# Mixture attention of a gated block: the first query tile's softmax and value product are issued without the second tile's, which are issued between the output products

## Chip, cores and metric

One Trainium2 chip, 8 cores. Every core runs the same program on another batch element's rows as its own (the inputs are rolled by the core's number), and the cores exchange nothing inside the kernel. The metric is the device time of the slowest core in microseconds (us); lower is better.

## What is computed

The block has four stages on x of shape (8, 256, 256): a linear cross mix, a quantised gated feed-forward, a cross attention, and a mixture layer. The change lies in the attention of the last stage, the mixture of attention, which each core computes for its own 256 rows:

```python
def _moa(x, gate_w, q_w, q_b, k_w, k_b, v_w, v_b, o_w, o_b, rel_table):
    gates = _topk_gates(x @ gate_w, KA)                     # 2 of 8 experts a row
    q = (jnp.einsum('bsd,edh->bseh', x, q_w) + q_b) * HD ** (-0.5)
    k = x @ k_w + k_b
    v = x @ v_w + v_b
    scores = jnp.einsum('bqeh,bkh->beqk', q, k)
    rel_s = jnp.einsum('bqeh,rh->beqr', q, rel_table)
    ...
    scores = scores + jnp.take_along_axis(rel_s, rel_idx[None, None], axis=-1)
    p = jax.nn.softmax(scores, axis=-1)
    ctx = jnp.einsum('beqk,bkh->bqeh', p, v)
    out = jnp.einsum('bqeh,ehd,bqe->bqd', ctx, o_w, gates)
    return out + jnp.einsum('bqe,ed->bqd', gates, o_b)
```

A normalisation and a mixture of 16 feed-forward experts (`_moe_ffn`) follow on the result.

## The kernel before

The kernel is written engine by engine: each engine has its own instruction list in program order, and semaphores (names beginning with m_, e_, n_) are the only tie between lists. An instruction that waits holds back all that stands behind it on its engine. PE is the matrix engine, DVE the vector engine, ACT the scalar engine, POOL the general one; SP only issues transfers.

A core's 256 query rows are two tiles of 128, t = 0 and t = 1, and each row has two chosen experts, j = 0 and j = 1. All of this part loops over t and j.

- The relative position term is skewed by a trip through device memory: `skew_out` writes it and `skew_in` reads it back, tile 0 on SP's queue and tile 1 on ACT's. The read raises `m_rin[t]`.
- DVE, lines 989 to 993: for each tile two score sums (custom instruction, one per j) that add the skewed term to the scores in PSUM and leave the row's extreme, then raise `m_nmax`.
- ACT, line 1309: the exponential of each (t, j), raises `m_exp`. Between them and the copies stands `first_weight_high(1)` (line 1302), a rounding copy of a weight for the experts.
- DVE, lines 995 to 1003: the row's reciprocal (L998), its product with the gate (L1000), and two scalings of 128x256 (L1003), which raise `m_p`.
- PE, line 1756 (`probabilities_turn`): four transposes of a tile's probabilities into PSUM; ACT copies them to pmT (L1314); PE, line 1762 (`attend`): the product with the values, two matmuls, raises `m_pv`.
- DVE, lines 1014 and 1016: the context of the tile is spread over the 8 experts by masks, in groups of experts, `CTX_GROUPS`: 2, 3 and 3 for tile 0, and 4 and 4 for tile 1. Each group is a multiply and a predicated copy and raises `m_cE`.
- PE, line 1775: the output products, one matmul per expert and tile (16 in all, 128x256). The trace has two records for each fp32 matmul.
- DVE then adds (L1025), takes the row statistics, POOL the power -1/2 (L396), and the experts' hidden products start at L1799.

POOL meanwhile splits weights into a high and a low part. Two of its instructions lie here: L509, a subtraction of 128x1024 with both inputs in SBUF, after ACT's `first_weight_high(0)`; and L513, the same for another weight, which waits for `m_cE` at 1, that is, for the first context group. DVE's own `w1_low(1)` (L974) is such a subtraction as well.

`warm(n, bank)` (L1356) is n matmuls on constants that keep PE busy; nothing reads their result.

```python
CTX_GROUPS = (((0, 2), (2, 5), (5, 8)), ((0, 4), (4, 8)))
...
            pool.wait_ge(m_cE, 1)
            pool.wait_ge(e_hi, 3)
            nc.gpsimd.tensor_tensor(w2l[:, 8:12], w2[:, 8:12], w2h[:, 8:12].bitcast(F32), ALU.subtract).then_inc(e_low, 1)
```

Of the kernel before, what the change touches and what calls it, by code (L numbers as in the profile page):

```python
# [16 lines left out]
U16 = mybir.dt.uint16  # L17
I16 = mybir.dt.int16
U32 = mybir.dt.uint32
ALU = mybir.AluOpType  # L20
# [3 lines left out]
P = 128  # L24
# [4 lines left out]
TB = S // P  # L29
# [6 lines left out]
CTX_GROUPS = (((0, 2), (2, 5), (5, 8)), ((0, 4), (4, 8)))  # L36
# [20 lines left out]
def gated_block_kernel(nc, a, out):  # L57
    with ExitStack() as ctx:
# [133 lines left out]
        mask = tail(EA, 2, S, dt=BF16)  # L192
# [56 lines left out]
        def bank(n):  # L249
            return ps[:, n, :]  # L250
# [279 lines left out]
        def _(dve):  # L530
            n_dv = [0]

            def then(ins):

                n_dv[0] += 1
                ins.then_inc(dv, 1)

            def after():

                dve.wait_ge(dv, n_dv[0])  # L540
# [431 lines left out]
            def w1_low(k):  # L972
                dve.wait_ge(e_hi, EF // 4 + k + 1)
                nc.vector.tensor_tensor(w1l[:, k, SECOND_HALF], w1[:, k, SECOND_HALF], w1h[:, k, SECOND_HALF].bitcast(F32), ALU.subtract)\  # L974
                    .then_inc(e_low, 1)
# [9 lines left out]
            nc.vector.tensor_tensor(val, ps[:, 0, 0:2 * HD].rearrange("p (k h) -> p k h", k=2),  # L985
                                    vb[:].unsqueeze(1).to_broadcast([P, 2, HD]), ALU.add).then_inc(m_v, 1)

            for t in range(TB):
                dve.wait_ge(m_smm, t + 1)
                dve.wait_ge(e_split, 2 * KD + 2 + t + 1)  # L990
                dve.wait_ge(m_rin[t], 16)
                for j in range(2):
                    nc.vector.tensor_tensor_reduce(pm[:, j, t, :], bank2(1 + t)[:, j, :], B[:, j, t, :], -float(HD) ** -0.5, 3.0e38,
                                                   ALU.add, ALU.min, mnm[:, 2 * t + j:2 * t + j + 1]).then_inc(m_nmax, 1)
            for t in range(TB):
                both = slice(2 * t, 2 * t + 2)
                dve.wait_ge(m_exp, 2 * t + 2)
                then(nc.vector.reciprocal(mrz[:, both], mz[:, both]))  # L998
                after()
                then(nc.vector.tensor_tensor(mrz[:, both], mrz[:, both], gj[:, t, :], ALU.mult))  # L1000
                after()
                for j in range(2):
                    nc.vector.tensor_scalar(pm[:, j, t, :], pm[:, j, t, :], mrz[:, 2 * t + j:2 * t + j + 1], None, ALU.mult)\  # L1003
                        .then_inc(m_p, 1)
            w1_low(1)

            for t in range(TB):
                dve.wait_ge(m_pv, t + 1)
                c = ps[:, (3, 0)[t], 0:2 * P].rearrange("p (j q) -> p j q", j=2)
                q = slice(t * P, (t + 1) * P)  # L1010
                for first, last in CTX_GROUPS[t]:
                    e = slice(first, last)
                    shape = [P, last - first, P]
                    then(nc.vector.tensor_tensor(ctxE[:, e, q], mask[:, e, 0, q], c[:, 0, :].unsqueeze(1).to_broadcast(shape), ALU.mult))
                    after()
                    nc.vector.copy_predicated(ctxE[:, e, q], mask[:, e, 1, q].bitcast(U16),
                                              c[:, 1, :].unsqueeze(1).to_broadcast(shape)).then_inc(m_cE, 1)


            for t in range(TB):  # L1020
# [44 lines left out]
        def _(act):  # L1065
# [235 lines left out]
            def first_weight_high(k):  # L1301
                nc.scalar.copy(w1h[:, k, SECOND_HALF], w1[:, k, SECOND_HALF]).then_inc(e_hi, 1)

            first_weight_high(0)
            for t in range(TB):
                for j in range(2):
                    n = 2 * t + j
                    act.wait_ge(m_nmax, n + 1)
                    nc.scalar.activation(pm[:, j, t, :], pm[:, j, t, :], ACT.Exp, scale=-1.0, bias=mnm[:, n:n + 1],
                                         accum_out=mz[:, n:n + 1]).then_inc(m_exp, 1)  # L1310
            first_weight_high(1)
            for t in range(TB):
                act.wait_ge(m_pturn, t + 1)
                nc.scalar.copy(pmT[:, :, :, t * P:(t + 1) * P], bank(6 + t).rearrange("p (k j q) -> p k j q", k=TB, j=2)).then_inc(m_pT, 1)  # L1314


            for t in range(TB):
# [19 lines left out]
        def _(pe):  # L1337
# [15 lines left out]
            def warm(n, bank_):  # L1353

                for _ in range(n):
                    mm(ps[:, bank_, 0:P], ident[:], ones[:], start=True, stop=True, skip_group_check=True)  # L1356
# [388 lines left out]
            pe.wait_ge(m_exp, 1)  # L1745
            warm(2, 6)
            pe.wait_ge(m_exp, 2)
            warm(2, 6)
            pe.wait_ge(m_p, 1)
            warm(1, 6)  # L1750

# [12 lines left out]
                ins.then_inc(m_pv, 1)  # L1764

            probabilities_turn(0)
            probabilities_turn(1)
            pe.wait_ge(m_v, 1)
            attend(0)
            attend(1)  # L1770
            for t in range(TB):
                for n, (first, last) in enumerate(CTX_GROUPS[t]):
                    pe.wait_ge(m_cE, t * len(CTX_GROUPS[0]) + n + 1)
                    for e in range(first, last):
                        ins = mm(ps[:, 4 + t, 0:D], ctxE[:, e, t * P:(t + 1) * P], ow[:, e, :], start=False, stop=(e == EA - 1),
                                 skip_group_check=True)
                ins.then_inc(m_omm, 1)
# [106 lines left out]
```

## Time and profile before

| | us |
|---|---|
| median of 3 runs | 228.02 (227.08 to 228.68) |
| profiled execution | 228.42 |
| its cores' spans | 222.5 to 226.3 |
| the page's core (core 1) | 225.8 |

Busy on the page's core: PE 202.7 us (90%), DVE 185.2 (82%), ACT 140.0 (62%), POOL 125.0 (55%).

In a row of the timeline the first number is the start in us from the span's start, the second the time until the last instruction of the row ends; "x2" means that two instructions are in it; in brackets is the idle time of the engine just before and what ended it. Instructions of one engine can overlap a little at their ends. Where a row begins with a line number it is a group: least, median and greatest duration in ns, then first and last start.

### The profile page before, as it was taken

The numbers are of one execution on the slowest core, as the hardware profiler recorded it, in microseconds if no ns is written. First come the engines' busy times: TensorE is split into PE (matmuls) and PEld (weight loads), VectorE is DVE, ScalarE is ACT, GpSimd is POOL, SyncE is SP. The second block draws the span as 40 slices with busy tenths as digits, with TensorE's granted clock in tenths as the row PEclk, the third lists the DMA queues.
The fourth block names the chain that finished last, engine by engine and source line by source line (L and its number), as shares of the span: only waits on it lengthen the run. The fifth ranks groups of instructions, "written<-read, shape, count | busy, mean of one in ns | idle before, by whom it ended". The sixth has DMA issues, their size and how long they took to land.

```text
span 225.8 us, 3494 instructions; the slowest of 8 cores (222.5 to 226.3 us)
## 1 busy us (share of the span) xinstructions
PE 202.7 (90%) x1212; PEld 175.8 (78%) x1212; DVE 185.2 (82%) x400; ACT 140.0 (62%) x260; POOL 125.0 (55%) x137
## 2 busy tenths in 40 slices
PE   2789999989999999999999249998998989999993
PEld 2679869967788787888888149887897867899993
DVE  0378989999999757799999989868788679787765
ACT  2046858458668646999999599666253470076550
POOL 6136857600058002999995599372399634564551
PEclk9999997999999999999999956999999999999998
DMA  4797484000000003000005999000000500000001
GB/s 113 212 349 274 151 265 126 3 0 0 0 0 4 0 0 96 0 0 0 0 3 192 337 280 308 0 3 0 1 3 0 134 5 3 0 0 4 0 0 46
DMA packets 7248, 16.44 MB, mean 73 GB/s; under 512 B 2296, under 2 KB 4928, under 8 KB 6720
## 3 DMA queue, kind: packets, MB, share of 16 engines
q1 hardware_dynamic: 6384, 15.83, 22.1%
q10 hardware_dynamic: 848, 0.40, 0.7%
q8 instruction: 9, 0.15, 0.3%
q14 instruction: 7, 0.06, 0.1%
HBM read 15.18 MB, written 1.05 MB: 72 GB/s over the span
## 4 chain that ended last, share of the span: by engine, by line
PE 37%; DVE 35%; ACT 12%; DMA 7%; issue 6%; POOL 1%; DVEq 0%; SPq 0%; POOLq 0%
PE ps L1343 13%; DVE gbuf L777 5%; PE ps L1379 5%; DMA ubuf<-in_L_xattn_WT 4%; DVE amx L704 4%; ACT ps L1236 3%; DVE amx L760 3%; PE ps L1615 2%; DVE sigbuf L771 2%; DVE amc L650 2%; PE ps L1799 2%; PE ps L1804 2%; PE ps L1800 2%; ACT sigbuf L1208 2%; ACT gbuf L1212 2%
## 5 line engine op out<-in xcount | busy, mean ns | idle before, releaser
L1356 PE MATMUL ps<-ones,ident 128*128 128x128 f32 x268 | 41.8, 317 | 12.4 <-DVE amx L823 6.0
L1356 PEld LDWEIGHTS ps<-ones,ident 128*128 128x128 f32 x268 | 39.0, 227 | 14.2 <-DVE amx L823 6.5
L1343 PE MATMUL ps<-xqh,wTh 128*128 128x512 f32 x94 | 37.5, 399 | 0.0
L1343 PE MATMUL ps<-xql,wTh 128*128 128x512 f32 x94 | 36.7, 390 | 0.0
L1343 PE MATMUL ps<-xqh,wTl 128*128 128x512 f32 x94 | 36.6, 389 | 0.0
L453 POOL TENSOR_SCALAR gbuf<-gbuf,sg 128x512 f32<-128x512 f32 x20 | 23.4, 1196 | 16.2 <-DVE gbuf L782 16.2
L1343 PEld LDWEIGHTS ps<-xql,wTh 128*128 128x128 f32 x94 | 17.6, 188 | 3.7
L1343 PEld LDWEIGHTS ps<-xqh,wTl 128*128 128x128 f32 x94 | 17.7, 188 | 3.4
L1343 PEld LDWEIGHTS ps<-xqh,wTh 128*128 128x128 f32 x94 | 17.7, 188 | 3.4
L1145 ACT COPY gbuf<-ps 128x512 f32<-128x512 f32 x24 | 13.9, 589 | 8.9 <-PE ps L1343 8.9
L704 DVE TENSOR_REDUCE amx<-gbuf 128x1 f32<-128x512 f32 x24 | 15.2, 679 | 4.4 <-ACT gbuf L1145 4.4
L1060 DVE SCALAR_TENSOR_TENSOR ubuf<-ps,ubuf 128x256 f32<-128x256 f32 x32 | 13.6, 479 | 5.1 <-PE ps L1343 5.1
L526 POOL TENSOR_TENSOR hidl<-ubuf,hidh 128x256 fp32r<-128x256 f32 x16 | 11.8, 739 | 10.8 <-ACT ubuf L1331 10.8
L410 POOL TENSOR_TENSOR ubuf<-ubuf,wabs 128x1536 f32<-128x1536 f32 x1 | 4.1, 4070 | 21.3 <-ACT ubuf L1091 21.3
L460 POOL TENSOR_SCALAR ubuf<-ubuf,cup 128x1536 f32<-128x1536 f32 (+2 forms) x9 | 12.4, 1402 | 5.6 <-DVE cup L804 5.6
L1379 PE MATMUL ps<-gbuf,ubuf 128*128 128x256 f32 x64 | 14.9, 384 | 0.4 <-DVE gbuf L590 0.4
L777 DVE CUSTOM_DVE_ANT_0 gbuf<-gbuf,sigbuf 128x2048 f32<-128x2048 f32 x6 | 14.3, 2382 | 0.7 <-ACT gbuf L1212 0.7
L760 DVE TENSOR_REDUCE amx<-ubuf 128x1 f32<-128x1024 f32 x12 | 14.5, 1206 | 0.0
L823 DVE CUSTOM_DVE_ANT_0 ubuf<-ps,ubuf 128x1536 f32<-128x1536 int16 (+2 forms) x9 | 13.9, 1576 | 0.6 <-ACT ps L1236 0.6
L396 POOL TENSOR_TENSOR rs<-ve,neghalf 128x4 f32<-128x4 f32 (+2 forms) x8 | 8.6, 1069 | 9.6 <-DVE ve L574 9.3
L1236 ACT ACTIVATE ps<-gbuf,magic,cup 128x1536 f32<-128x1536 f32 (+1 forms) x8 | 12.6, 1580 | 1.8 <-DVE amx L823 1.0
L1379 PEld LDWEIGHTS ps<-gbuf,ubuf 128*128 128x128 f32 x64 | 11.8, 190 | 2.5 <-DVE gbuf L590 0.6
(342 smaller groups left out, 538.8 us busy)
## 6 DMA issues: line engine op xcount, KB each, us to landing
xwbuf<-in_L_ffn_ff_w SPq DMA_DIRECT2D x2, 2048.0 KB, 17.7
x<-in_x SPq DMA_DIRECT2D x4, 512.0 KB, 11.5
ubuf<-in_ctxT SPq DMA_DIRECT2D x2, 1024.0 KB, 14.6
xwbuf<-in_L_ffn_q_w SPq DMA_DIRECT2D x1, 1024.0 KB, 5.5
xwbuf<-in_L_ffn_o_w SPq DMA_DIRECT2D x1, 1024.0 KB, 8.0
gbuf<-in_L_ffn_w_gate SPq DMA_DIRECT2D x1, 768.0 KB, 16.6
ubuf<-in_L_ffn_w_up SPq DMA_DIRECT2D x1, 768.0 KB, 4.8
ubuf<-in_L_ffn_w_down SPq DMA_DIRECT2D x1, 768.0 KB, 6.5
```

Source lines behind the costliest of these rows:

```text
L453: nc.gpsimd.tensor_scalar(piece, piece, sg[:, 1:2], MAGIC, ALU.mult, ALU.add).then_inc(g_rnd, 1)
L460: nc.gpsimd.tensor_scalar(ubuf[:, first:last], ubuf[:, first:last], cup[:, 0:1], MAGIC, ALU.mult, ALU.add)\
L704: nc.vector.tensor_reduce(amx[:, n:n + 1], g[:, m, CH * j:CH * j + CH], AX.X, ALU.max, apply_absolute_value=True)\
L760: nc.vector.tensor_reduce(amx[:, 24 + n:25 + n], u[:, 2 * h:2 * h + 2, CH * j:CH * j + CH], AX.XY, ALU.max)\
L777: nc.vector.tensor_tensor_reduce(g[:, m, :], g[:, m, :], low16(sig[:, m % 2, :], U16), 1.0, 0.0, ALU.mult, ALU.max, amx[:, 40 + m:41 + m]) ...
L823: nc.vector.tensor_tensor_reduce(ubuf[:, first:last], low_half(product_rounded(n), I16), low_half(ubuf[:, first:last], I16), 1.0, 0.0, ALU ...
L1060: ins = nc.vector.scalar_tensor_tensor(acc[:, t, :], expert_out(e, t), nG[:, t, e:e + 1], acc[:, t, :], ALU.mult, ALU.add)
L1145: nc.scalar.copy(g[:, m, CH * j:CH * j + CH], bank(2 + n % 6)).then_inc(g_ev, 1)
L1236: nc.scalar.activation(product_rounded(n), gbuf[:, first:last], ACT.Identity, scale=cup[:, 1:2], bias=magic[:])\
L1343: ins = mm(out_, w[w_], v[v_], start=start and n == 0, stop=stop and n == 2, skip_group_check=True)
L1356: mm(ps[:, bank_, 0:P], ident[:], ones[:], start=True, stop=True, skip_group_check=True)
L1379: ins = mm(bank2(2 + b % 3)[:, t, :], xT[:, k, c0:c0 + P], w0s[:, k, :], start=(k == 0), stop=(k == KD - 1), skip_group_check=True)
```

## The change

On DVE, tile 0's score sums are followed by its own probabilities, and then by tile 1's sums; tile 1's probabilities stand behind tile 0's first context group. On ACT, tile 0's exponentials, the weight's rounding and the copy of tile 0's turned probabilities stand before tile 1's exponentials. On PE, tile 1's transposes stand between tile 0's first and second group of output products, and tile 1's value product between the second and the third. Of the constant matmuls one stands fewer behind `m_exp`, one more before the first value product, and two more behind it. No arithmetic is added or taken away. POOL's and SP's lists are the same.

```diff
--- before.py
+++ after.py
@@ -985,14 +985,17 @@
             nc.vector.tensor_tensor(val, ps[:, 0, 0:2 * HD].rearrange("p (k h) -> p k h", k=2),
                                     vb[:].unsqueeze(1).to_broadcast([P, 2, HD]), ALU.add).then_inc(m_v, 1)
 
-            for t in range(TB):
+            def score_sum(t):
+
                 dve.wait_ge(m_smm, t + 1)
                 dve.wait_ge(e_split, 2 * KD + 2 + t + 1)
                 dve.wait_ge(m_rin[t], 16)
                 for j in range(2):
                     nc.vector.tensor_tensor_reduce(pm[:, j, t, :], bank2(1 + t)[:, j, :], B[:, j, t, :], -float(HD) ** -0.5, 3.0e38,
                                                    ALU.add, ALU.min, mnm[:, 2 * t + j:2 * t + j + 1]).then_inc(m_nmax, 1)
-            for t in range(TB):
+
+            def probabilities(t):
+
                 both = slice(2 * t, 2 * t + 2)
                 dve.wait_ge(m_exp, 2 * t + 2)
                 then(nc.vector.reciprocal(mrz[:, both], mz[:, both]))
@@ -1002,19 +1005,30 @@
                 for j in range(2):
                     nc.vector.tensor_scalar(pm[:, j, t, :], pm[:, j, t, :], mrz[:, 2 * t + j:2 * t + j + 1], None, ALU.mult)\
                         .then_inc(m_p, 1)
-            w1_low(1)
-
-            for t in range(TB):
+
+            def context_group(t, n):
+
                 dve.wait_ge(m_pv, t + 1)
                 c = ps[:, (3, 0)[t], 0:2 * P].rearrange("p (j q) -> p j q", j=2)
                 q = slice(t * P, (t + 1) * P)
-                for first, last in CTX_GROUPS[t]:
-                    e = slice(first, last)
-                    shape = [P, last - first, P]
-                    then(nc.vector.tensor_tensor(ctxE[:, e, q], mask[:, e, 0, q], c[:, 0, :].unsqueeze(1).to_broadcast(shape), ALU.mult))
-                    after()
-                    nc.vector.copy_predicated(ctxE[:, e, q], mask[:, e, 1, q].bitcast(U16),
-                                              c[:, 1, :].unsqueeze(1).to_broadcast(shape)).then_inc(m_cE, 1)
+                first, last = CTX_GROUPS[t][n]
+                e = slice(first, last)
+                shape = [P, last - first, P]
+                then(nc.vector.tensor_tensor(ctxE[:, e, q], mask[:, e, 0, q], c[:, 0, :].unsqueeze(1).to_broadcast(shape), ALU.mult))
+                after()
+                nc.vector.copy_predicated(ctxE[:, e, q], mask[:, e, 1, q].bitcast(U16),
+                                          c[:, 1, :].unsqueeze(1).to_broadcast(shape)).then_inc(m_cE, 1)
+
+            score_sum(0)
+            probabilities(0)
+            score_sum(1)
+            w1_low(1)
+            context_group(0, 0)
+            probabilities(1)
+            context_group(0, 1)
+            context_group(0, 2)
+            context_group(1, 0)
+            context_group(1, 1)
 
 
             for t in range(TB):
@@ -1302,16 +1316,24 @@
                 nc.scalar.copy(w1h[:, k, SECOND_HALF], w1[:, k, SECOND_HALF]).then_inc(e_hi, 1)
 
             first_weight_high(0)
-            for t in range(TB):
+            def exponentials(t):
+
                 for j in range(2):
                     n = 2 * t + j
                     act.wait_ge(m_nmax, n + 1)
                     nc.scalar.activation(pm[:, j, t, :], pm[:, j, t, :], ACT.Exp, scale=-1.0, bias=mnm[:, n:n + 1],
                                          accum_out=mz[:, n:n + 1]).then_inc(m_exp, 1)
-            first_weight_high(1)
-            for t in range(TB):
+
+            def probabilities_turned(t):
+
                 act.wait_ge(m_pturn, t + 1)
                 nc.scalar.copy(pmT[:, :, :, t * P:(t + 1) * P], bank(6 + t).rearrange("p (k j q) -> p k j q", k=TB, j=2)).then_inc(m_pT, 1)
+
+            exponentials(0)
+            first_weight_high(1)
+            probabilities_turned(0)
+            exponentials(1)
+            probabilities_turned(1)
 
 
             for t in range(TB):
@@ -1745,7 +1767,7 @@
             pe.wait_ge(m_exp, 1)
             warm(2, 6)
             pe.wait_ge(m_exp, 2)
-            warm(2, 6)
+            warm(1, 6)
             pe.wait_ge(m_p, 1)
             warm(1, 6)
 
@@ -1764,12 +1786,16 @@
                 ins.then_inc(m_pv, 1)
 
             probabilities_turn(0)
-            probabilities_turn(1)
             pe.wait_ge(m_v, 1)
+            warm(1, 7)
             attend(0)
-            attend(1)
+            warm(2, 7)
             for t in range(TB):
                 for n, (first, last) in enumerate(CTX_GROUPS[t]):
+                    if t == 0 and n == 1:
+                        probabilities_turn(1)
+                    if t == 0 and n == 2:
+                        attend(1)
                     pe.wait_ge(m_cE, t * len(CTX_GROUPS[0]) + n + 1)
                     for e in range(first, last):
                         ins = mm(ps[:, 4 + t, 0:D], ctxE[:, e, t * P:(t + 1) * P], ow[:, e, :], start=False, stop=(e == EA - 1),
```

The order on DVE, at the same twelve places of its list: in the kernel before, from the last read-out of tile 1's second score sum. L998 to L1003 are the probabilities (reciprocal, gate product, two scalings), L974 is `w1_low(1)`, L1014 and L1016 the first context group.

```order
L993 ISA gbuf 128x1
L998 RECIPROCAL gbuf<-gbuf 128x2 [waits m_exp]
L1000 TENSOR_TENSOR gbuf<-gbuf 128x2 [waits dv]
L1003 TENSOR_SCALAR gbuf<-gbuf 128x256 [waits dv]
L1003 TENSOR_SCALAR gbuf<-gbuf 128x256
L998 RECIPROCAL gbuf<-gbuf 128x2 [waits m_exp]
L1000 TENSOR_TENSOR gbuf<-gbuf 128x2 [waits dv]
L1003 TENSOR_SCALAR gbuf<-gbuf 128x256 [waits dv]
L1003 TENSOR_SCALAR gbuf<-gbuf 128x256
L974 TENSOR_TENSOR w1l_61<-xwbuf,w1h_63 128x1024 [waits e_hi]
L1014 TENSOR_TENSOR ubuf<-gbuf,ps 128x2x128 [waits m_pv]
L1016 COPY_PREDICATED ubuf<-gbuf,ps 128x2x128 [waits dv]
```

And in the changed kernel, where the same instructions have the lines L994 (sums), L1001, L1003 and L1006 (probabilities) and L1017 and L1019 (context):

```order
L1006 TENSOR_SCALAR gbuf<-gbuf 128x256
L994 ISA gbuf<-ps,gbuf 128x256 [waits m_rin1,e_split,m_smm]
L994 ISA gbuf 128x1
L994 ISA gbuf<-ps,gbuf 128x256
L994 ISA gbuf 128x1
L974 TENSOR_TENSOR w1l_61<-xwbuf,w1h_63 128x1024 [waits e_hi]
L1017 TENSOR_TENSOR ubuf<-gbuf,ps 128x2x128 [waits m_pv]
L1019 COPY_PREDICATED ubuf<-gbuf,ps 128x2x128 [waits dv]
L1001 RECIPROCAL gbuf<-gbuf 128x2 [waits m_exp]
L1003 TENSOR_TENSOR gbuf<-gbuf 128x2 [waits dv]
L1006 TENSOR_SCALAR gbuf<-gbuf 128x256 [waits dv]
L1006 TENSOR_SCALAR gbuf<-gbuf 128x256
```

Tile 0's probabilities have moved ahead of tile 1's sums, and tile 1's have moved behind the first context group.

The order on PE before, from the second tile's transposes: L1762 is the value product of tile 0 and then of tile 1, L1775 the output products.

```order
L1756 MATMUL ps<-ident,gbuf 128x128 [waits m_p]
L1756 MATMUL ps<-ident,gbuf 128x128 x3
L1762 MATMUL ps<-gbuf 128x256 [waits m_pT,m_v]
L1762 MATMUL ps<-gbuf 128x256
L1762 MATMUL ps<-gbuf 128x256 [waits m_pT]
L1762 MATMUL ps<-gbuf 128x256
L1775 MATMUL ps<-xwbuf,ubuf 128x256 [waits m_cE]
L1775 MATMUL ps<-xwbuf,ubuf 128x256
L1775 MATMUL ps<-xwbuf,ubuf 128x256 [waits m_cE]
L1775 MATMUL ps<-xwbuf,ubuf 128x256 x2
```

And in the changed kernel, from the first value product (L1784); L1378 are constant matmuls, L1801 the output products, L1778 the transposes of tile 1:

```order
L1784 MATMUL ps<-gbuf 128x256 [waits m_pT]
L1784 MATMUL ps<-gbuf 128x256
L1378 MATMUL ps<-ones,ident 128x128 x2
L1801 MATMUL ps<-xwbuf,ubuf 128x256 [waits m_cE]
L1801 MATMUL ps<-xwbuf,ubuf 128x256
L1778 MATMUL ps<-ident,gbuf 128x128 [waits m_p]
L1778 MATMUL ps<-ident,gbuf 128x128 x3
L1801 MATMUL ps<-xwbuf,ubuf 128x256 [waits m_cE]
L1801 MATMUL ps<-xwbuf,ubuf 128x256 x2
L1784 MATMUL ps<-gbuf 128x256 [waits m_pT]
L1784 MATMUL ps<-gbuf 128x256
```

Tile 1's transposes and its value product have moved from before the output products to between tile 0's three groups.

## Rows read from the trace of the kernel before

**Rows 1.** Cores: span and mean granted clock of TensorE; the slowest.

```profile
core 0: 226.3 us, clock 0.976
```

**Rows 2.** Timeline of DVE, core 1, from tile 0's first score sum.

```profile
180.03 0.42 DVE L993 CUSTOM_DVE_ANT_0 gbuf<-ps,gbuf 128x256 f32<-128x256 f32 x1 [2.01 <-DMA gbuf<-skew]
...
181.55 0.43 DVE L993 CUSTOM_DVE_ANT_0 gbuf<-ps,gbuf 128x256 f32<-128x256 f32 x1 [0.75 <-DMA gbuf<-skew]
...
182.25 0.16 DVE L998 RECIPROCAL gbuf<-gbuf 128x2 f32<-128x2 f32 x1
182.44 0.24 DVE L1000 TENSOR_TENSOR gbuf<-gbuf 128x2 f32<-128x2 f32 x1
182.72 0.61 DVE L1003 TENSOR_SCALAR gbuf<-gbuf 128x256 f32<-128x256 f32 x2
...
185.96 0.42 DVE L1014 TENSOR_TENSOR ubuf<-gbuf,ps 128x256 f32<-128x256 bf16 x1 [0.57 <-PE ps L1762]
186.42 0.44 DVE L1016 COPY_PREDICATED ubuf<-gbuf,ps 128x256 f32<-128x256 uint16 x1
186.75 0.55 DVE L1014 TENSOR_TENSOR ubuf<-gbuf,ps 128x384 f32<-128x384 bf16 x1
187.34 0.60 DVE L1016 COPY_PREDICATED ubuf<-gbuf,ps 128x384 f32<-128x384 uint16 x1
...
188.88 0.67 DVE L1014 TENSOR_TENSOR ubuf<-gbuf,ps 128x512 f32<-128x512 bf16 x1
189.59 0.73 DVE L1016 COPY_PREDICATED ubuf<-gbuf,ps 128x512 f32<-128x512 uint16 x1
...
194.33 0.42 DVE L1025 TENSOR_TENSOR gbuf<-gbuf,ps 128x256 f32<-128x256 f32 x1 [0.38 <-PE ps L1775]
```

**Rows 3.** Timeline of ACT, core 1: exponentials of tile 0, first copy.

```profile
180.50 0.51 ACT L1309 ACTIVATE gbuf<-gbuf 128x256 f32<-128x256 f32 x1 [0.27 <-DVE gbuf L993]
...
181.41 0.19 ACT L1309 ACTIVATION_READ_ACCUMULATOR gbuf<-gbuf 128x1 f32 x1
...
184.09 0.59 ACT L1314 COPY gbuf<-ps 128x512 f32<-128x512 f32 x1
```

**Rows 4.** Timeline of PE, core 1: transposes, value products, output products.

```profile
183.45 0.60 PE L1756 MATMUL ps<-ident,gbuf 128*128 128x128 f32 x4
...
184.82 1.97 PE L1762 MATMUL ps<-gbuf 128*128 128x256 f32 x8
186.91 7.39 PE L1775 MATMUL ps<-xwbuf,ubuf 128*128 128x256 f32 x32
```

**Rows 5.** Timeline of POOL, core 1: the two weight subtractions.

```profile
180.31 2.36 POOL L509 TENSOR_TENSOR w1l<-xwbuf,w1h 128x1024 fp32r<-128x1024 f32 x1 [1.63 <-ACT w1h L1302]
186.94 2.36 POOL L513 TENSOR_TENSOR w2l<-xwbuf,w2h 128x1024 fp32r<-128x1024 f32 x1 [4.27 <-DVE ubuf L1016]
```

**Rows 6.** Line L945 (group), and the timelines of POOL and DVE beside it.

```profile
L945 DVE TENSOR_TENSOR gbuf<-gbuf x1: 163/163/163, 165.6 to 165.6; 128x2 f32<-128x2 f32 x1
200.80 0.77 POOL L526 TENSOR_TENSOR hidl<-ubuf,hidh 128x256 fp32r<-128x256 f32 x1 [2.13 <-ACT ubuf L1331]
201.00 0.58 DVE L945 TENSOR_TENSOR ubuf<-ubuf 128x2 f32<-128x2 f32 x1
```

**Rows 7.** Timeline, core 1: the same scaling without and with POOL beside it.

```profile
195.54 0.41 DVE L858 TENSOR_SCALAR ubuf<-gbuf 128x256 f32<-128x256 f32 x1
196.35 0.96 POOL L518 TENSOR_SCALAR ubuf<-gbuf,tg 128x256 f32<-128x256 f32 x2
196.39 0.58 DVE L858 TENSOR_SCALAR ubuf<-gbuf 128x256 f32<-128x256 f32 x1 [0.45 <-POOL gbuf L396]
```

**Rows 8.** Stretches of core 1: busy time and calls by engine, granted clock, DMA.

```profile
125.00:131.00 6.00, 0.71 (x4) 0.52 (x4) 5.33 (x17) 3.62 (x4) 3.99 (x4) 0.82 1.06 314
```

**Rows 9.** Timelines of core 0: DVE's scalings of tile 0, POOL's L509.

```profile
183.26 0.62 DVE L1003 TENSOR_SCALAR gbuf<-gbuf 128x256 f32<-128x256 f32 x2
180.67 2.36 POOL L509 TENSOR_TENSOR w1l<-xwbuf,w1h 128x1024 fp32r<-128x1024 f32 x1 [1.77 <-ACT w1h L1302]
```

## The prediction

> **What bounds the kernel now.** I read the spans of the cores first: the slowest is core 0 with 226.3 us [rows 1], and the page is that of core 1 with 225.8 us. The sum is worked out on core 1 and then carried to core 0. Next I followed the chain of waits through this part: tile 1's return from device memory, DVE's score sums, DVE's probabilities, PE's transposes, the value product, DVE's contexts, and the addition L1025. Then I read the timelines of the four engines over that stretch.
>
> DVE gets tile 0's skewed term at 180.03 and tile 1's at 181.55, and only then turns to probabilities, at 182.25 [rows 2]. The first value product starts at 184.82, the output products run as one block from 186.91 for 7.39 us, and L1025, which waits for them, starts at 194.33 [rows 4, 2]. In that block PE is the limit: DVE has the last context group long before PE needs it, since L1025 of tile 1 waits for PE and not for a context. 7.39 us for 16 products is 0.46 us each. What stands behind L1025 of tile 1 is one rigid chain (statistics, POOL's power, turning, hidden products), so what this start moves by, the end moves by.
>
> **The start of tile 0.** The change lets tile 0's probabilities begin when its own exponentials are done. These run from 180.50 to 181.41 + 0.19 = 181.60 [rows 3]. L998 could start at about 181.64, L1000 0.19 us behind it [rows 2], and as much again behind that the scalings L1003, at about 182.03 where they now start at 182.72: 0.69 us earlier.
>
> I do not count that gain, because of POOL. L509 subtracts two SBUF operands from 180.31 to 182.67 [rows 5]. L1000 has two inputs in SBUF too, only two elements each, and it took 0.24 us and ended at 182.68, with L509. The clearer case is the same operation in the gating: 163 ns alone, 0.58 us at 201.00 while POOL's subtraction ran from 200.80 to 201.57; it ended at 201.58 [rows 6]. So DVE does not run slower beside POOL, it stands still until POOL's instruction is over. In the changed kernel L1000 would meet L509 in the middle, end with it at 182.68, and the scalings start at 182.72 as before. On core 1 the gain is 0. On core 0 L509 ends at 180.67 + 2.36 = 183.03 and the scalings start at 183.26 now [rows 9]; they can start at 183.08, a gain of 0.18 us.
>
> The scalings are of one SBUF input. Beside POOL's scaling L518 the like of them took 0.58 us instead of 0.41 [rows 7], with L518's two instructions 0.48 us each: it lost what was left of one of them. I take them as blocked too, but nothing hangs on it, for L1000 stands ahead of them.
>
> The Trainium skill (SBUF — State Buffer, section on the two separate sides) says that VectorE and GpSimd share one pair of SBUF ports as an exclusive lock held for a whole instruction, which VectorE needs with two SBUF inputs or in a two-port mode. By that rule the sum is the one below; if the ports were shared by bandwidth, DVE's part would at most double and the sum would be that of the rival "slowed". The trace agrees with the lock, at 0.58 us against 0.163.
>
> Hidden work: tile 1's sums (two, about 0.7 us) now stand where tile 1's probabilities stood (about 1.0 us), and DVE had 0.57 us idle ahead of the first context [rows 2], so w1_low and the sums stay covered. Tile 1's exponentials wait on ACT for the copy of 184.09 + 0.59 = 184.68 [rows 3], then take 1.10 us, to 185.8; they are wanted at 186.75, so 0.95 us of cover remain. Were that gone, each us of it would be a us of the chain. The constant matmuls lie in waits of PE.
>
> **The second tile, now in line.** The value product is at 184.82 as before, the first context group at 185.96, ready at 186.86, its two products at 186.91 [rows 2, 4].
> 1. Tile 1's L998 starts at 186.75, where the second group started. L1000 follows at 186.94. L513 starts on POOL at 186.94 as well [rows 5], released by that same first context group, and runs 2.36 us, to 189.30. Whoever comes first, DVE loses: if L1000 slips in, the scalings behind it meet L513. They start at 189.35 instead of about 187.15. This is 2.2 us on the path, the largest term, and the change makes it: before, only context work, which has PSUM inputs and ran at its normal length, lay beside L513.
> 2. The scalings take 0.61 us, less 0.1 of overlap; the second context group starts at 189.86, and is ready 187.34 + 0.60 - 186.75 = 1.19 us later [rows 2], at 191.05. PE starts it at 191.10. PE's transposes of tile 1 (0.60 us, [rows 4]) and ACT's copy (0.59 us, [rows 3]) lie in that time and cost nothing; uncovered they would cost 1.2 us.
> 3. Three products, 3 x 0.46 = 1.38 us: 192.48. Only now comes tile 1's value product. Its context starts 185.96 - 184.82 = 1.14 us after it, at 193.62. DVE has finished tile 0's groups by then.
> 4. The first group of four takes 189.59 + 0.73 - 188.88 = 1.44 us [rows 2]: 195.06. The last three products of tile 0 end before, at 192.48 + 0.92 + 1.38 = 194.8.
> 5. Eight products from 195.11, 8 x 0.46 = 3.68 us: 198.79. L1025 of tile 1 at 198.82, against 194.33: **4.5 us later** on core 1. DVE's last group of four is ready in time. In parts: the second context group starts 3.1 us later (2.2 us blocked, 0.9 us of tile 1's probabilities themselves), and the other 1.4 us is that the value product of tile 1, its context and the wait for it now lie in line with the products.
>
> On core 0 it is 4.5 - 0.18 = 4.3 us. The profiled execution took 228.42 us, of which core 0's span is 226.3; it becomes 232.7. The median of the runs shown is 0.4 us below it, 228.02, and that is what is compared: 228.02 + 4.3 = **232.3 us**, 1.9% slower.
>
> **Rivals.**
> - **Not blocked.** POOL does not hold DVE up in these places. For it: L998, a one-input operation of two elements, ran beside L509 in 0.16 us. Then the scalings of tile 0 start at 182.03, the value product 2.10 us later at 184.13, the first context at 185.27, tile 1's probabilities at 186.06, the second group at 187.0, ready at 188.2; then 1.38 + 1.14 + 1.44 + 0.05 + 3.68 + 0.08 = 7.8 us: 196.0, that is +1.6 us, or 229.6. This ends on the other side of what can be measured: not slower. It decides if L1006 of tile 1 starts less than 1 us after its L1001.
> - **Slowed.** DVE loses 0.17 us for each scaling, as in [rows 7]: twice two of them, 0.7 us, on top of 1.6: 230.3.
> - **Covered.** Tile 1's work is hidden behind tile 0's output products, which is what the order could do at best. For it: PE is the limit of the block, and DVE has room. Then only the start counts (-0.69) and the transposes now within the block (+0.60): 227.9. It decides if PE's products run without a gap; against it stands that the value product of tile 1 waits for the third group's turn and 2.6 us (1.14 + 1.44) lie behind it, with only 1.4 us of products as cover.
> - **The clock.** PE now idles over 2 us behind the first two products. In the stage from 125 to 131, with 0.71 us of PE work in 6 us, the granted clock fell to a mean of 0.82 [rows 8], that is to 1.2 GHz for part of it. If it falls here too, some 3 us of PE's work take twice as long, less what waits swallow: +2 to 3 us more, 235. Against: that fall came in a stage with hardly any PE work for 6 us, and the longest gap here is 2.2 us between busy stretches.
>
> **How the numbers follow.** Main forecast 0.68, with 231.5 to 233.3 as its own range (a product at 0.43 to 0.46 us, L513's end by 0.1, and the spread of the three runs). Not blocked 0.12, slowed 0.06, covered 0.06, clock 0.06, something else 0.02. The range of 229.3 to 233.3 takes in the first three. About 1% is what a measurement of this kernel can tell from no change, so slower means above 230.3: main, clock and half of "slowed", 0.77; faster means below 225.7, for which no case speaks, 0.02; the same has the rest, 0.21.
>
> **What would show it.** In the profile after: L1006 of tile 1 starts at the end of L513, over 2 us behind its L1001; L1003 of tile 0 ends together with L509; PE has three gaps among L1801, the longest over 2 us behind the first two products and the last about 0.3 us ahead of tile 1's; the first value product starts no more than 0.2 us earlier relative to tile 1's return on the slow cores; from the first value product to L1039 of tile 1 it is 14.0 us where it was 9.5. If L1003 and L1006 show their undisturbed durations beside a busy POOL, the largest term is wrong and 229.6 is right.

## The result and the profile after

| | before | after |
|---|---|---|
| median, us (5 runs each) | 228.02 (227.08 to 229.38) | 233.87 (232.81 to 234.46) |
| ratio | | 1.0272 (1.0239 to 1.0304) |
| profiled execution, us | 228.42 | 234.27 |
| spans of its cores, us | 222.5 to 226.3 | 228.7 to 232.5 |
| first value product to last addition, us | 9.5 on every core | 15.3 to 16.4 |

The change makes the kernel 2.7% slower by the ratio; the two medians lie 5.85 us apart. The forecast was slower, at 232.3 us; the measured time lies above its range, which ended at 233.3. Some executions of most kernels here, the kernel before too, ran several per cent longer with cores at a lower granted clock; medians, ratios and times in this text leave them out.

The last row of the table runs from the start of tile 0's value product on PE (L1762 before, L1784 after) to the start of tile 1's addition on DVE (L1025, L1039). It is read on all eight cores, and I use it below because neither the uneven return of the two tiles nor the spread of the cores is in it. The sum of the prediction had 14.0 us there.

First core 1, which answers to [rows 2, 4, 5]. The timeline of DVE, same columns as before; L994 is a score sum, L1003 the gate product, L1006 the scalings, L1017 and L1019 the contexts:

```profile
178.69 0.42 DVE L994 CUSTOM_DVE_ANT_0 gbuf<-ps,gbuf 128x256 f32<-128x256 f32 x1 [2.25 <-DMA gbuf<-skew]
...
180.29 0.17 DVE L1001 RECIPROCAL gbuf<-gbuf 128x2 f32<-128x2 f32 x1 [0.82 <-ACT gbuf L1324]
180.49 0.91 DVE L1003 TENSOR_TENSOR gbuf<-gbuf 128x2 f32<-128x2 f32 x1
181.43 0.62 DVE L1006 TENSOR_SCALAR gbuf<-gbuf 128x256 f32<-128x256 f32 x2
...
184.61 0.42 DVE L1017 TENSOR_TENSOR ubuf<-gbuf,ps 128x256 f32<-128x256 bf16 x1 [0.74 <-PE ps L1784]
185.06 0.44 DVE L1019 COPY_PREDICATED ubuf<-gbuf,ps 128x256 f32<-128x256 uint16 x1
185.40 0.16 DVE L1001 RECIPROCAL gbuf<-gbuf 128x2 f32<-128x2 f32 x1
185.59 2.35 DVE L1003 TENSOR_TENSOR gbuf<-gbuf 128x2 f32<-128x2 f32 x1
187.98 0.61 DVE L1006 TENSOR_SCALAR gbuf<-gbuf 128x256 f32<-128x256 f32 x2
188.51 0.54 DVE L1017 TENSOR_TENSOR ubuf<-gbuf,ps 128x384 f32<-128x384 bf16 x1
...
193.87 0.69 DVE L1017 TENSOR_TENSOR ubuf<-gbuf,ps 128x512 f32<-128x512 bf16 x1 [3.15 <-PE ps L1784]
...
199.13 0.42 DVE L1039 TENSOR_TENSOR gbuf<-gbuf,ps 128x256 f32<-128x256 f32 x1 [0.18 <-PE ps L1801]
```

The timeline of POOL on the same core:

```profile
179.02 2.36 POOL L509 TENSOR_TENSOR w1l<-xwbuf,w1h 128x1024 fp32r<-128x1024 f32 x1 [1.92 <-ACT w1h L1316]
185.58 2.34 POOL L513 TENSOR_TENSOR w2l<-xwbuf,w2h 128x1024 fp32r<-128x1024 f32 x1 [4.20 <-DVE ubuf L1019]
```

Read the two together. DVE's product of 128x2 elements took 0.91 us and ended 0.02 us behind L509; for tile 1 it took 2.35 us, and ended 0.02 us behind L513, which had started 0.01 us ahead of it. The 2.35 us stand on all eight cores. The reciprocal L1001 of tile 0 ran beside L509 in 0.17 us; that of tile 1 was over before L513 started.

The timeline of PE on core 1; L1784 is the value product, L1801 the output products, L1778 tile 1's transposes:

```profile
183.44 1.13 PE L1784 MATMUL ps<-gbuf 128*128 128x256 f32 x4 [0.45 <-ACT gbuf L1330]
184.41 0.61 PE L1378 MATMUL ps<-ones,ident 128*128 128x128 f32 x4
185.56 1.13 PE L1801 MATMUL ps<-xwbuf,ubuf 128*128 128x256 f32 x4 [0.54 <-DVE ubuf L1019]
188.65 0.66 PE L1778 MATMUL ps<-ident,gbuf 128*128 128x128 f32 x4 [1.96 <-DVE gbuf L1006]
189.72 2.41 PE L1801 MATMUL ps<-xwbuf,ubuf 128*128 128x256 f32 x6 [0.42 <-DVE ubuf L1019]
191.93 1.91 PE L1784 MATMUL ps<-gbuf 128*128 128x256 f32 x4
193.63 1.50 PE L1801 MATMUL ps<-xwbuf,ubuf 128*128 128x256 f32 x6
195.37 3.72 PE L1801 MATMUL ps<-xwbuf,ubuf 128*128 128x256 f32 x16 [0.24 <-DVE ubuf L1019]
```

The gaps are close to those of the forecast (1.96, 0.42 and 0.24 us; it had over 2 us for the longest and about 0.3 us for the last). What is new is in the second column: the second value product took 1.91 us where the first, the same two matmuls, took 1.13, and the three products before it 2.41 us where the three behind it took 1.50. The stretches of core 1 say why; the third figure from the end is the granted clock, the figure with (x11) in the first row is PE's busy time:

```profile
184.00:187.00 3.00, 2.15 (x11) 1.45 (x9) 2.32 (x4) 0.37 (x2) 1.42 (x1) 1.00 0.00 0
187.00:190.00 3.00, 0.93 (x5) 0.70 (x6) 2.93 (x6) 0.59 (x1) 0.93 (x1) 1.00 0.03 5
190.00:191.00 1.00, 1.00 (x4) 0.85 (x4) 0.69 (x2) 0.00 (x0) 0.00 (x0) 0.64 0.00 0
191.00:193.00 2.00, 2.00 (x6) 1.57 (x5) 0.00 (x0) 0.00 (x0) 0.00 (x0) 0.50 0.00 0
```

PE was busy 0.93 us of the 3 us from 187, and behind them the grant fell to 0.50, from 2.4 to 1.2 GHz. It did so on all eight cores, and on core 7, the slowest, it fell twice:

```profile
181.00:183.00 2.00, 0.85 (x7) 0.86 (x8) 1.96 (x8) 0.25 (x1) 0.69 (x1) 1.00 0.00 0
183.00:184.00 1.00, 0.55 (x4) 0.36 (x3) 1.00 (x3) 0.89 (x2) 0.00 (x0) 0.85 0.00 0
184.00:187.00 3.00, 2.87 (x9) 2.21 (x10) 1.25 (x5) 0.68 (x4) 0.17 (x1) 0.50 0.00 0
187.00:190.00 3.00, 1.17 (x5) 0.72 (x6) 2.96 (x4) 0.00 (x0) 2.18 (x1) 0.98 0.00 0
190.00:191.00 1.00, 0.58 (x5) 0.34 (x5) 0.97 (x3) 0.41 (x1) 0.00 (x0) 0.76 0.00 0
191.00:194.00 3.00, 3.00 (x7) 2.46 (x8) 0.94 (x2) 0.18 (x1) 0.00 (x0) 0.51 0.02 5
```

Cores 0, 6 and 7 had two falls in this part, a first at 183.70 to 184.19 us and one behind the long gap. Core 2 had a single one that lasted twice as long as the others: the grant was at 0.50 from 186.04, the last 0.4 us of its long gap, to 192.87. These four took 16.05 to 16.4 us from the first value product to the last addition; the other four, with one fall each, took 15.3 to 15.7. In the kernel before no core had any fall here.

### The profile page after: what moved, and what is told of

The parts are those of the page before. It is cut to its first block, busy times and chain, and to the rows that moved or that the text cites. A ratio compares the mean times of both kernels' runs of the same rounds, so it can differ in the third digit from the quotient of the medians.

```text
span 232.5 us, 3501 instructions; the slowest of 8 cores (228.7 to 232.5 us)
## 1 busy us (share of the span) xinstructions
PE 204.7 (88%) x1216; PEld 176.4 (76%) x1216; DVE 188.7 (81%) x400; ACT 140.1 (60%) x260; POOL 125.2 (54%) x137
## 3 DMA queue, kind: packets, MB, share of 16 engines
q1 hardware_dynamic: 6384, 15.83, 23.3%
## 4 chain that ended last, share of the span: by engine, by line
DVE 36%; PE 31%; ACT 11%; DMA 10%; issue 7%; SPq 2%; POOL 1%; DVEq 0%; ACTq 0%; POOLq 0%
PE ps L1365 12%; DMA gbuf<-in_L_ffn_w_gate 8%; DVE gbuf L777 5%; DVE amx L704 4%; ACT ps L1250 3%; DVE amx L760 3%; PE ps L1637 2%; DVE wabs L544 2%; DVE sigbuf L771 2%; DVE amc L650 2%; DMA skew<-gbuf 2%; PE ps L1378 2%; PE ps L1825 2%; PE ps L1830 2%; PE ps L1826 2%
## 5 line engine op out<-in xcount | busy, mean ns | idle before, releaser
L1378 PE MATMUL ps<-ones,ident 128*128 128x128 f32 x272 | 41.1, 306 | 13.5 <-DVE amx L823 6.2
L1378 PEld LDWEIGHTS ps<-ones,ident 128*128 128x128 f32 x272 | 37.9, 217 | 15.8 <-DVE amx L823 7.1
L453 POOL TENSOR_SCALAR gbuf<-gbuf,sg 128x512 f32<-128x512 f32 x20 | 23.4, 1196 | 16.2 <-DVE gbuf L782 16.2
L1074 DVE SCALAR_TENSOR_TENSOR ubuf<-ps,ubuf 128x256 f32<-128x256 f32 x32 | 13.6, 479 | 5.2 <-PE ps L1365 5.1
L526 POOL TENSOR_TENSOR hidl<-ubuf,hidh 128x256 fp32r<-128x256 f32 x16 | 11.8, 740 | 10.8 <-ACT ubuf L1353 10.8
L1401 PE MATMUL ps<-gbuf,ubuf 128*128 128x256 f32 x64 | 14.9, 384 | 0.4 <-DVE gbuf L590 0.4
L396 POOL TENSOR_TENSOR gbuf<-gbuf,neghalf 128x1 f32<-128x1 f32 (+1 forms) x7 | 5.2, 745 | 16.4 <-DVE gbuf L1041 10.9
L1401 PEld LDWEIGHTS ps<-gbuf,ubuf 128*128 128x128 f32 x64 | 11.8, 190 | 2.5 <-DVE gbuf L590 0.6
```

The source lines that it names most:

```text
L453: nc.gpsimd.tensor_scalar(piece, piece, sg[:, 1:2], MAGIC, ALU.mult, ALU.add).then_inc(g_rnd, 1)
L1074: ins = nc.vector.scalar_tensor_tensor(acc[:, t, :], expert_out(e, t), nG[:, t, e:e + 1], acc[:, t, :], ALU.mult, ALU.add)
L1401: ins = mm(bank2(2 + b % 3)[:, t, :], xT[:, k, c0:c0 + P], w0s[:, k, :], start=(k == 0), stop=(k == KD - 1), skip_group_check=True)
```

## The experiments

All are compared with the kernel before on the same chip. "Value product to addition" is the row of the table above, over the eight cores. To set a run beside its expectation, I multiply its ratio by the time from which that expectation reckons: 228.02 us for e1 to e4 and e9, 227.3 us for e5 to e8.

| kernel | ratio to before (95%) | first sum to value product, us | value product to addition, us |
|---|---|---|---|
| before | 1 | 4.1 to 5.5 | 9.5 |
| after | 1.0272 (1.0239 to 1.0304) | 4.0 to 5.1 | 15.3 to 16.4 |
| e1 L513 late | 1.0108 (1.0048 to 1.0168) | 4.0 to 5.3 | 11.8, one core 12.5 |
| e2 constants | 1.0189 (1.0143 to 1.0234) | 4.8 to 5.4 | 14.0 |
| e3 L513 late, constants | 1.0122 (1.0073 to 1.0171) | 4.3 to 4.9 | 11.8 |
| e4 both late, constants | 1.0106 (1.0049 to 1.0162) | 4.3 to 4.8 | 11.8 |
| e5, e10 both late | about 1.01, no interval | 4.0 (e10: 4.0 to 4.4) | 11.8 |
| e6 before, no constants | 1.0044 (1.0009 to 1.0079) | 4.6 to 6.4 | 10.5 to 11.0 |
| e7 tile 0 early only | 1.0016 (0.9981 to 1.0051) | 4.1 | 10.5 |
| e8 before, block | 1.0177 (1.0071 to 1.0284) | 6.1 to 6.9 | 9.5, four cores 10.3 to 10.8 |
| e9 constants in the long gap | 1.0180 (1.0097 to 1.0264) | 4.0 to 5.6 | 14.0, two cores 14.7 and 14.9 |

**e1, the block of tile 1 taken away.** POOL's L513 no longer starts with the first context group:

```diff
-            pool.wait_ge(m_cE, 1)
+            pool.wait_ge(m_p, 4)
             pool.wait_ge(e_hi, 3)
```

> The changed kernel, with one wait changed: POOL's weight subtraction L513 waits for all four scalings of the probabilities, not for the first context group. Theory 'blocked': DVE's gate product of tile 1, which took 2.35 us beside L513, takes 0.16 us again, the second context group starts 2.2 us earlier, and the time falls by 2.2 us, 233.9 to 231.7. If the clock also no longer falls in tile 1's part, since PE's gap of 2.0 us is gone, it falls by another 0.5 to 1 us, to about 231. Rival 'not the port': the 2.35 us belong to the operation or to its semaphore, and the time stays at 233.9.

Core 1, timelines of POOL and DVE:

```profile
186.97 2.38 POOL L513 TENSOR_TENSOR w2l<-xwbuf,w2h 128x1024 fp32r<-128x1024 f32 x1 [5.11 <-DVE gbuf L1006]
186.08 0.16 DVE L1003 TENSOR_TENSOR gbuf<-gbuf 128x2 f32<-128x2 f32 x1
186.27 0.62 DVE L1006 TENSOR_SCALAR gbuf<-gbuf 128x256 f32<-128x256 f32 x2
```

The gate product is back at 0.16 us, and the part from value product to addition is 11.8 us on seven cores. Against the changed kernel the ratio fell by 1.64 points, 3.7 us: more than the 2.2 us of the block, and the falls of the clock went from eleven over the eight cores to one (core 2, which has the 12.5 us). On 228.02 us it is 230.5 us, 0.5 us below the lower figure expected; the interval reaches from 229.1 to 231.9. The rival is out.

**e2, the clock held up with the block in place.** Only constant matmuls are added:

```diff
             pe.wait_ge(m_exp, 2)
-            warm(1, 6)
+            warm(5, 6)
...
             pe.wait_ge(m_v, 1)
-            warm(1, 7)
+            warm(3, 7)
             attend(0)
-            warm(2, 7)
+            warm(4, 7)
...
                     if t == 0 and n == 1:
+                        warm(9, 6)
                         probabilities_turn(1)
+                        warm(2, 6)
```

> The changed kernel with more constant matmuls in PE's waits and nothing else: 4 more behind the second exponential, 2 before and 2 behind the first value product, 9 before tile 1's transposes, 2 behind them. DVE stays blocked beside L513. Theory 'clock on top': the granted clock stays at 1.00 in this stretch, the first value product to the last addition takes 14.0 us where the changed kernel took 15.3 to 16.4, and the time falls by about 1.5 us to 232.3, the sum of the blind prediction. Rival 'clock swallowed by waits': PE's slower work lies in waits for DVE, and the time stays at 233.9. A second rival: the clock falls whatever PE does.

Core 5, its slowest; timelines of PE and DVE, and a stretch:

```profile
185.34 1.13 PE L1784 MATMUL ps<-gbuf 128*128 128x256 f32 x4
...
193.04 1.03 PE L1784 MATMUL ps<-gbuf 128*128 128x256 f32 x4
```

```profile
187.49 2.36 DVE L1003 TENSOR_TENSOR gbuf<-gbuf 128x2 f32<-128x2 f32 x1
...
199.36 0.42 DVE L1039 TENSOR_TENSOR gbuf<-gbuf,ps 128x256 f32<-128x256 f32 x1 [0.18 <-PE ps L1803]
```

```profile
190.00:200.00 10.00, 9.75 (x54) 8.26 (x53) 8.08 (x17) 0.59 (x1) 1.48 (x1) 1.00 0.00 0
```

The block is there in full, 2.36 us, the grant is 1.00, both value products take their usual time, and from 185.34 to 199.36 it is 14.02 us. All eight cores have 14.0. The ratio of 1.0189 on 228.02 us is 232.3 us, which is what the prediction's sum gave without the clock. The clock thus costs the changed kernel 1.3 to 2.4 us on a core, and in the time 0.83 points, 1.9 us; the intervals of the two ratios just do not overlap (1.0234 and 1.0239), so that last size is rough. The constants also put the value product off in e2, to 4.8 to 5.4 us behind the first sum against 4.0 to 5.1. Both rivals are out.

**e3 and e4, both terms taken away, and L509 too.** e3 is e1 and e2 together, with one constant matmul ahead of tile 1's transposes in place of nine. e4 makes L509 wait as well:

```diff
+            pool.wait_ge(m_p, 4)
             pool.wait_ge(e_hi, EF // 4 + 1)
```

> Both: L513 waits for the four scalings, and constant matmuls in PE's waits (1 before tile 1's transposes, since the long gap is gone). If block and clock are the two terms that stand above the plain order, and add up: 232.3 - 2.2 = 230.1, so 1.0% over the kernel before: what is left is the second tile's work in line with the products. Rival 'the order is free': 228.0.

> As the run before, and POOL's L509 waits for the four scalings too, so that DVE's gate product of tile 0 no longer meets it. Theory: the scalings of tile 0 start 0.4 us behind the last exponential (2.0 us behind the first score sum) instead of with L509's end, 0.7 us earlier on the middle core, and the time is 229.3. If the start of tile 0 is not what the end hangs on: 230.1 as the run before.

e3 gives 1.0122, on 228.02 us 230.8; expected were 230.1, which lies inside its interval. What is left above the kernel before is 11.8 against 9.5 us, the new order itself. e4, at 230.4, did not become clearly faster than e3; expected were 229.3. Its gate product of tile 0 is undisturbed on all cores and the scalings start 1.99 us behind the first sum, yet the value product comes 4.3 to 4.8 us behind that sum: the constant matmuls that I had added stood in its way. This run therefore does not say what L509 costs.

**e5 and e10, both POOL instructions late and no constants added.** The changed kernel with the two edits of POOL alone.

> The changed kernel; POOL's L509 and L513 both wait for the four scalings, and no constant matmul is added. The scalings of tile 0 start 2.0 us behind the first score sum on every core and, without the added constant matmuls, the first value product 4.1 us behind it, where it was 4.3 to 4.8 in the run with both late and warm. From there 11.8 us to the last addition, if the clock holds: 15.9 us in all, 0.5 us less than that run, so 229.0 by its 229.5. If the clock falls on some core: up to 0.7 us more.

> The kernel with POOL's L509 and L513 both behind the four scalings, a second time, on another set of executions. 15.83 us from the first score sum to the last addition on every core, as in the first profile, against 13.6 to 15.0 before: 1.0% over the kernel before, 0.8 to 1.3%.

The first profile has 15.83 us from the first sum to the last addition on all eight cores (4.00 + 11.83), where 15.9 was expected, and no fall of the clock; the second has 15.83 on six cores, and 15.96 and 16.2 on two. Each run gave only two times, so there is no interval: 229.6, 230.4, 230.5 and 229.3, about 1% over the 227.3 to 228.6 us of the kernel before beside the second. That e5 is 0.5 us faster than e4, as expected from the earlier value product, these few times do not show. With both late and no constants added, no core's clock fell here in either profile. From the first sum to the last addition the cores of the kernel before took 13.6 to 15.0 us, so 15.83 us is 0.8 to 2.2 us more: of the 2.3 us that the order adds behind the value product, the earlier start gives a part back.

**e6, the clock's price in the old order.** The kernel before without its 11 constant matmuls of this part:

```diff
-            warm(6, 6)
             pe.wait_ge(m_exp, 1)
-            warm(2, 6)
             pe.wait_ge(m_exp, 2)
-            warm(2, 6)
             pe.wait_ge(m_p, 1)
-            warm(1, 6)
```

> The kernel before, without the 11 constant matmuls between the last bias product and tile 0's transposes; nothing reads their results. It prices the clock in the old order. Theory: the granted clock falls to half in this part on most cores, and there PE's block of output products is the limit, so each us at half costs half a us: about 3.4 us at half, 1.0 to 1.7 us more than the kernel before, 228.4 to 229.0 on this chip's 227.3. Rival: it makes no difference, since the gaps are as long as they were: 227.3.

Core 7, timeline of PE and two stretches:

```profile
183.12 2.00 PE L1752 MATMUL ps<-ident,gbuf 128*128 128x128 f32 x8 [4.71 <-DVE gbuf L1003]
184.98 3.75 PE L1758 MATMUL ps<-gbuf 128*128 128x256 f32 x8
188.53 7.39 PE L1771 MATMUL ps<-xwbuf,ubuf 128*128 128x256 f32 x32
```

```profile
183.00:187.00 4.00, 3.88 (x13) 3.11 (x14) 2.04 (x5) 2.03 (x3) 0.00 (x0) 0.50 0.00 0
187.00:189.00 2.00, 2.00 (x7) 1.53 (x6) 1.87 (x5) 0.00 (x0) 0.96 (x1) 0.50 0.00 0
```

The clock fell on all eight cores, the value products took 3.75 us instead of 1.97 [rows 4], and the time rose by 0.44%, 1.0 us. That is the low end of what I expected. On six cores the half clock was over before the block of output products began; on cores 1 and 7 it reached 0.3 and 0.6 us into it, and on core 7 the block, the long row, still took 7.39 us.

**e7, only tile 0's head start.** Tile 1 is no longer put off: DVE does its probabilities ahead of the first context group, PE its transposes ahead of all output products and its value product behind the first two; L509 is late as in e4, L513 waits for the first context group as in the changed kernel.

```diff
-            context_group(0, 0)
             probabilities(1)
+            context_group(0, 0)
             context_group(0, 1)
...
-            probabilities_turned(0)
-            exponentials(1)
+            exponentials(1, (0,))
+            probabilities_turned(0)
+            exponentials(1, (1,))
             probabilities_turned(1)
...
-            warm(2, 7)
+            warm(2, 6)
+            probabilities_turn(1)
+            warm(2, 6)
...
                     if t == 0 and n == 1:
-                        probabilities_turn(1)
-                    if t == 0 and n == 2:
                         attend(1)
```

> Only the first half of the change is kept: tile 0's sums, probabilities and value product run ahead, but tile 1 follows at once. DVE does tile 1's probabilities ahead of the first context group, ACT one exponential of tile 1 on each side of the first copy, PE tile 1's transposes ahead of all output products and its value product behind the first two. POOL's L509 waits for the four scalings. Theory: the output products start 6.65 us behind the first score sum and then run without a gap, 14.7 us in all against 13.6 to 15.0 in the kernel before, so the time is that of the kernel before within 0.4 us, 227.3 to 227.7. It is then tile 1's delay, not tile 0's start, that costs what is left. Rival: the gain of the start carries through, 0.7 us faster.

Core 3, timeline of PE:

```profile
185.22 1.13 PE L1786 MATMUL ps<-gbuf 128*128 128x256 f32 x4 [0.50 <-ACT gbuf L1331]
187.71 1.03 PE L1803 MATMUL ps<-xwbuf,ubuf 128*128 128x256 f32 x4
188.57 1.03 PE L1786 MATMUL ps<-gbuf 128*128 128x256 f32 x4
189.43 6.21 PE L1803 MATMUL ps<-xwbuf,ubuf 128*128 128x256 f32 x28
```

From the first product PE runs without a gap, as in the kernel before, and from first sum to last addition it is 14.56 us on every core, where the kernel before has 13.6 to 15.0. The time is that of the kernel before, 1.0016 with 1 in the interval. The value product comes 4.1 us behind the first sum where it was 4.1 to 5.5, and that is given back behind it, 10.5 us against 9.5. So putting tile 0 first gains nothing here that can be measured, even undisturbed, and most of the 1% of e5 belongs to putting tile 1 off. No version that I tried beats the kernel before.

**e8, the block alone in the old order.** The kernel before, in which L513 follows L509 at once:

```diff
-            pool.wait_ge(m_cE, 1)
+            pool.wait_ge(m_exp, 1)
             pool.wait_ge(e_hi, 3)
```

> The kernel before with one wait changed: POOL's L513 waits for the first exponential instead of the first context group, so that it follows L509 at once and lies beside DVE's probabilities. It prices the block alone, in the old order. Theory 'blocked': DVE's gate product or scalings of tile 0 stand until L513 ends, 2.2 to 2.4 us, and with them the output products: 227.3 becomes 229.6. Rival 'not the port': 227.3.

Timelines of POOL and DVE, first core 5 and then core 4:

```profile
179.60 2.35 POOL L513 TENSOR_TENSOR w2l<-xwbuf,w2h 128x1024 fp32r<-128x1024 f32 x1
179.59 2.37 DVE L1000 TENSOR_TENSOR gbuf<-gbuf 128x2 f32<-128x2 f32 x1
182.00 0.62 DVE L1003 TENSOR_SCALAR gbuf<-gbuf 128x256 f32<-128x256 f32 x2
```

```profile
183.20 2.36 POOL L513 TENSOR_TENSOR w2l<-xwbuf,w2h 128x1024 fp32r<-128x1024 f32 x1
183.18 0.16 DVE L1000 TENSOR_TENSOR gbuf<-gbuf 128x2 f32<-128x2 f32 x1
183.38 2.60 DVE L1003 TENSOR_SCALAR gbuf<-gbuf 128x256 f32<-128x256 f32 x2
```

The kernel became 1.8% slower, 4.0 us with an interval of 1.6 to 6.5, where 2.3 us were expected. The gate product took 1.5 to 2.4 us on seven cores, and first sum to last addition is 15.9 to 17.5 us where it was 13.6 to 15.0. On four cores (0, 1, 3 and 6) the clock fell as well, which adds 0.8 to 1.3 us behind the value product. How the 4.0 us divide is not shown beyond that. Core 4 shows what the forecast had left open: there the gate product slipped through, and the two scalings, of one SBUF input each, took 2.60 us instead of 0.62. They are blocked too, the first of them to the end of L513.

**e9, which gap makes which fall.** The changed kernel with e2's constants in the long gap only (nine ahead of tile 1's transposes, two behind).

> The changed kernel with 9 constant matmuls ahead of tile 1's transposes and 2 behind them, and none at the start of tile 0. The clock fell at two places in the changed kernel: on all cores behind the long gap, and on four of them already between 183 and 186 us. If the long gap causes the second fall, no core falls there any more, and the ones that fall at the start (0 to 4 of 8) still do. Their slower work ends in a DVE wait in part: 232 to 232.5 on the scale where the changed kernel has 233.9, against 232.1 with all the constant matmuls. If one core is slow for the start's sake the time is that of the slowest and nearer 232.9.

The second fall is gone on all eight cores. The first is there on cores 6 and 7, and these are the two on which the gate product of tile 0 was held up longest, 1.22 us each, against 0.16 to 0.40 on the others; in the changed kernel the three cores with the early fall, 0, 6 and 7, had 1.22, 0.98 and 1.15 us. The expectation counts core 2 as a fourth; its fall lies in the long gap, and its gate product took 0.33 us. So the early fall goes with a long block by L509, but the block alone does not decide it: in e1 cores with 0.95 and 1.23 us were spared. No core fell in e5 and e10, where L509 is late. Whether the one constant matmul that the change took from behind the exponentials has a part in it, no run tests by itself. The time is 1.0180, on 228.02 us 232.1; with two slow cores the expectation was nearer 232.9, and the interval, 230.2 to 234.0, holds both.

## Why the prediction was right on the block and the order, and wrong on the clock

- **What bounds the part, and that the start carries to the end: right.** From the addition to the hidden products it is 4.4 us before and after.
- **Start of tile 0: right for core 1 and the slow cores, not for all.** On cores 0, 1, 6 and 7 the gate product took 0.91 to 1.22 us beside L509, and on core 1 the scalings started 2.74 us behind the first sum, against 2.69 before. On cores 2 to 5 it took only 0.16 to 0.43 us, and the value product came 4.0 to 4.3 us behind the first sum. Over the eight cores that distance has a median of 4.5 us, against 4.9 before: a gain of 0.4 us, where the sum had 0 to 0.18.
- **Block of 2.2 us by L513: right.** 2.35 us on every core in place of 0.16; e1 takes it away and e8 puts it into the kernel before. The rivals "not blocked" and "slowed" are refuted by the same row. The Trainium skill (SBUF — State Buffer, section on the two separate sides) calls the shared port pair a lock held for the whole instruction, and counts two-port modes among its users; the trace agrees, with e8's 2.60 us for the one-input scalings. The reading of [rows 7] was not exact: that scaling started 0.44 us before the end of L518's first instruction, lost 0.17 us and ended 0.14 us behind it. In e8, on core 4, the scaling held to the end of L513 ended 0.15 us behind it as well.
- **The second tile in line: right.** Forecast were 14.0 us from value product to addition, and e2 has 14.0; without the block it is 11.8, where 14.0 - 2.2 = 11.8. Of these the order costs 11.8 - 9.5 = 2.3 us.
- **"Covered": refuted** by the 11.8 us of e1, and e7 shows that even an order in which PE's output products run without a gap gains nothing.
- **The step that failed is the clock's place in the sum.** The prediction took full clock for the whole part, so that the clock's term in the sum was nothing, and left the fall to a rival with a chance of 0.06. It came on every core and on three of them twice. The argument against it, "that fall came in a stage with hardly any PE work for 6 us, and the longest gap here is 2.2 us between busy stretches", did not hold: the longest gap was 2.0 us, and the grant fell behind it, on core 1 with PE busy 0.93 us of the 3 us from 187. The term measures 1.3 to 2.4 us on a core and 1.9 us in the time; 232.3 + 1.9 = 234.2, against 233.87. That is no second test, since e2's time is itself 232.3 us; the test is that the clock held up brings back the forecast's 14.0 us on every core. With that term the sum lies above the range, as the measured time does. The rival's own price, 2 to 3 us, was somewhat high, and its place half right: it named the long gap, but not the gap at tile 0's start, where L509 holds DVE and the change also took one constant matmul away.

## What to carry to other kernels

When a move puts a vector-engine operation with two SBUF inputs, or a one-input scaling like the ones here, beside a general-engine instruction that the same event releases, count the rest of that instruction as a wait, however small the operation is: 128x2 elements waited 2.2 us here. When a sum comes out with a new wait on the matrix engine, look at how much work is left around it, and carry the clock as a term of the sum with a range of its own. A tile that is put off costs the part of its chain for which the limiting engine has no other work, 2.3 us here; a head start for the other tile did not pay for it.

## What the runs showed of the hardware that I had not expected

- In the changed kernel the clock fell on core 1 behind gaps of 1.96 and 0.42 us only, and on core 7 at 183.70, behind a gap of 1.29 us and within one of 0.45 us, with PE busy 0.85 us of the 2 us from 181.
- At a near tie POOL went first: L513 started 0.01 us ahead of DVE's product in the changed kernel, and in e8, on core 5, 0.01 us behind it, and DVE stood still both times. With DVE 0.02 us ahead (core 4 of e8) the product got through. Each case of e8 is one core.
- More constant matmuls than the gap holds put the real work off: in e4 the value product came 0.3 to 0.8 us later than in e5 with its 4.0.
